# A ripple-attention and expert layer: quartered logits, expert groups spread over less of attention, POOL adds handed to DVE and 16 gathers moved ahead

**Trace summary.** How to read it: one execution, slowest core, us unless ns; L and a number is a source line. 1 busy time by engine, 2 the same in 40 slices (tenths; PEclk the granted TensorE clock), 3 DMA queues, 4 the chain that set the end, 5 groups by cost and what they waited for, 6 DMA issues and landing times. The chain is left out here.

```text
span 1356.9 us, 23035 instructions
## 1 busy us (share of the span) xinstructions
PE 1033.6 (76%) x7312; PEld 752.9 (55%) x7312; DVE 1118.9 (82%) x1935; ACT 539.3 (40%) x1055; POOL 527.2 (39%) x399
## 2 busy tenths in 40 slices
PE   5657783282099988885789889898989998377776
PEld 4546673162044577772466667676767665265554
DVE  7889998898969689996888888888878888377776
ACT  4389992333446633331133233333333323233332
POOL 0100000000010777734544344444434434777775
PEclk9869997596589999998899999999999999588888
DMA  8448787896940245533476767686767774477664
GB/s 279 176 168 271 226 258 266 290 327 206 342 152 1 100 151 181 178 114 111 137 231 198 231 197 236 193 242 188 235 204 228 221 242 135 134 215 211 210 213 151
DMA packets 245976, 272.96 MB, mean 201 GB/s; under 512 B 22129, under 2 KB 229234, under 8 KB 242802
## 3 DMA queue, kind: packets, MB, share of 16 engines
q1 hardware_dynamic: 195810, 191.27, 44.9%
q10 hardware_dynamic: 37776, 46.80, 9.9%
q0 software_dynamic: 12288, 33.57, 7.8%
HBM read 170.63 MB, written 100.93 MB: 200 GB/s over the span
## 5 line engine op out<-in xcount | busy, mean ns | idle before, releaser
L1787 POOL TENSOR_TENSOR j_acc<-j_acc,j_pr 128x1024 f32<-128x1024 f32 x80 | 190.4, 2380 | 12.7 <-DVEq L1856 1.5
L1667 PEld LDWEIGHTS j_hp<-j_xT,j_wa 128*128 128x128 f32 x1280 | 155.1, 192 | 9.6 <-issue 4.8
L1667 PE MATMUL j_hp<-j_xT,j_wa 128*128 128x128 f32 x1280 | 156.0, 275 | 1.8 <-ACT j_xT L1728 1.2
L1940 POOL DMA_INDIRECT m_gt<-slots_out,GIDX x128 | 139.9, 1093 | 41.4 <-issue 38.7
L1167 POOL DMA_INDIRECT slots_in<-g_xr,SIDX x108 | 119.1, 1103 | 65.4 <-issue 64.1
L1692 PE MATMUL j_slot<-V,SH 128*128 128x512 f32 x224 | 114.4, 631 | 22.0 <-DVE j_pr L1848 18.0
L1692 PE MATMUL j_slot<-K,SH 128*128 128x512 f32 x224 | 113.3, 622 | 22.9 <-DVE j_prod L1817 14.0
L1825 DVE TENSOR_REDUCE j_sc<-j_prod 128x32 f32<-128x1024 f32 x104 | 127.7, 1228 | 3.6
L1138 POOL IOTA h_ie<- 128x32 f32 x1 | 0.2, 158 | 328.2 <-POOLq L89 328.2
L1787 POOL TENSOR_TENSOR j_acc<-j_pr 128x1024 f32<-128x1024 f32 x8 | 18.8, 2350 | 270.3 <-DVEq L1856 270.3
L1741 ACT COPY j_ob<-j_op 128x512 f32<-128x512 f32 x80 | 46.9, 586 | 160.1 <-PE j_op L1679 160.0
(11 more groups left out here) (306 smaller groups left out, 2431.1 us busy)
## 6 DMA issues: line engine op xcount, KB each, us to landing
j_wa<-in_L_ffn_W_dram SPq DMA_DIRECT2D x320, 128.0 KB, 2.2
slots_in<-zero SPq DMA_DIRECT2D x20, 1024.0 KB, 11.2
j_xs<-slots_in SPq DMA_DIRECT2D x80, 256.0 KB, 3.3
j_wb<-in_L_ffn_W_dram SPq DMA_DIRECT2D x160, 128.0 KB, 2.6
slots_out<-j_ob ACTq DMA_DIRECT2D x80, 256.0 KB, 3.0
v_powers<-c_v SPq DMA_DIRECT2D x16, 1024.0 KB, 4.0
e_table<-v_powers SPq DMA_DIRECT2D x32, 512.0 KB, 6.7
c_table<-padded_taps SPq DMA_DIRECT2D x26, 512.0 KB, 5.5
```

Of the source, the lines that this page charges most:

```text
L1667: last = pe.matmul(hp[b][:, i, own], WA[b][:, t, i, d, :], xT[b][:, d, own], start=(d == 0), stop=(d == KD - 1))
L1787: pool.tensor_tensor(dst, first[:], PR[n % NPR][:], ALU.add).then_inc(folded, 1)
L1940: pool.indirect_dma_start(gt[b][:, n, :], None, o_dram, bass.IndirectOffsetOnAxis(GIDX[:, j, n:n + 1], 0)).then_inc(got[b], 16)
```

**Starting point.**

| what | value |
|---|---|
| median of three executions | 1348.43 us (1341.66 to 1358.72) |
| the profiled execution, its own time | 1358.66 us |
| span of its trace | 1356.9 us |
| busy share of the span: PE, DVE, ACT, POOL | 76%, 82%, 40%, 39% |
| POOL gathers in the last stage, L1940 | 128, mean 1093 ns, 139.9 us busy and 41.4 us idle before them |
| DVE idle before the sums at L2037, released by the gathers' DMA | 43.1 us |
| POOL adds, L1787 | 88, mean 2380 ns (80 of them) and 2350 ns |
| chain that ended last | POOL 8%, issue 5%, all else 0% of the span |

**Task.**

```python
# attention: 8 heads of 32 features; offsets 0, 1, 2, 4, ... 2048
sc = jnp.einsum('bhsd,bhskd->bhsk', qh, kg) / np.sqrt(d)     # kg: keys `offset` tokens back
sc = jnp.where(valid[None, None], sc, -jnp.inf)
w = jax.nn.softmax(sc, axis=-1)
tele = jnp.einsum('bhsk,bhskd->bhsd', w, vg)                 # sum of 13 weighed values
h = (tele + conv_h + low).transpose(0, 2, 1, 3).reshape(b, s, c)
return x + h @ Wo
...
# experts
scores = jax.nn.softmax(xf @ Wg, axis=-1)                    # logits: 4096 tokens x 32 experts
weights, indices = jax.lax.top_k(scores, TOP_K)              # TOP_K = 4
for e in range(E):
    xg = xf[tok]                                             # tokens of expert e
    out = swiglu(xg, W1[e], W2[e], W3[e]) * w[:, None]
    y = y.at[tok].add(out)
...
x = x + s * _silu(y + z)                                     # z: the shared expert
```

**Change tried.** The logits are computed in four quarters of eight tiles, each quarter on its own 32 of 128 partitions, by four times as many matmuls; eight transposes replace 32, and the order of the logits in the two banks changes with them. The plan of the expert groups ends a quarter of a head's steps earlier. In the last head POOL adds the first six products; DVE adds the last seven and then POOL's sum. POOL then waits for the last groups' outputs in DRAM and issues the gathers of the first four tiles inside the attention stage; their buffers are those of the expert weights, which are dead by then. The last stage's gathers begin at tile 4.

```diff
+LQ = P // NE
...
-        LT = k.sb("f_lt", [NE, NJ, P])
-        lgt = [k.ps(f"f_lgt{b}", [NE, NJ, P // NBK]) for b in range(2)]
+        LT = k.sb("f_lt", [P, NJ // LQ, P])
+        lgt = [k.ps(f"f_lgt{b}", [P, NJ // LQ, P // NBK]) for b in range(2)]
...
-                        last = pe.matmul(lgt[i % 2][:], WG[:, d, :], XT[:, d, :, block_columns(i)],
-                                         start=(d == 0), stop=(d == D // P - 1))
+                        for q in range(LQ):
+                            js = slice(q * NJ // LQ, (q + 1) * NJ // LQ)
+                            last = pe.matmul(lgt[i % 2][q * NE:(q + 1) * NE, :, :], WG[:, d, :], XT[:, d, js, block_columns(i)],
+                                             start=(d == 0), stop=(d == D // P - 1))
...
-                for j in range(NJ):
-                    last = pe.transpose(LG[j // (NJ // 2)][:, j % (NJ // 2) * NE:(j % (NJ // 2) + 1) * NE], LT[:, j, :],
-                                        ident[0:NE, 0:NE])
+                for j in range(NJ // LQ):
+                    last = pe.transpose(LG[j // LQ][:, j % LQ * P:(j % LQ + 1) * P], LT[:, j, :], ident[:])
...
-        lg = [bank[n][:].rearrange("p (j e) -> p j e", e=NE) for n in range(2)]
+        lg = [bank[n][:].rearrange("p (j q e) -> p q j e", q=LQ, e=NE) for n in range(2)]
...
+                def logits_of(j):
+
+                    q, m = j // (NJ // LQ), j % (NJ // LQ)
+                    return lg[m // LQ][:, q, m % LQ, :]
...
-                        ve.max(M8[:, j, :], lg[n][:, j % (NJ // 2), :])
+                        ve.max(M8[:, j, :], logits_of(j))
...
+                def by_bank(a):
+                    return a.rearrange("p (q n j) e -> p n q j e", q=LQ, n=2)
...
-                    own = slice(n * NJ // 2, (n + 1) * NJ // 2)
-                    link(ve.tensor_tensor(E[:, own, :], lg[n], top[:, own, :].to_broadcast([P, NJ // 2, NE]), ALU.subtract))
+                    link(ve.tensor_tensor(by_bank(E)[:, n], lg[n], by_bank(top)[:, n].to_broadcast([P, LQ, LQ, NE]),
+                                          ALU.subtract))
...
+    BY_DVE = 7
...
-    START, END = 44.0, elapsed(STEPS * NH - 1)
+    START, END = 44.0, elapsed(STEPS * NH - 1 - STEPS // 4)
...
-        WA = [k.sb(f"j_wa{b}", [P, 2, 2, KD, HM]) for b in range(2)]
-        WB = [k.sb(f"j_wb{r}", [P, 2, D]) for r in range(RING)]
+        WA = [GT0[b][:].rearrange("p n d -> p (n d)").rearrange("p (t i k m) -> p t i k m", t=2, i=2, k=KD) for b in range(2)]
+        WB = [GT0[2 + r // 2][:, 2 * (r % 2):2 * (r % 2) + 2, :] for r in range(RING)]
...
-                    for i in range(1, NO):
+                    for i in range(1, NO if h < NH - 1 else NO - BY_DVE):
...
+                pool.wait_ge(o_ready, NGR)
+                for b in range(2):
+                    pool.wait_ge(stored[b], 8 * NGR)
+                for j in range(RING):
+                    for n in range(TOPK):
+                        pool.indirect_dma_start(GT0[j][:, n, :], None, o_dram,
+                                                bass.IndirectOffsetOnAxis(GIDX[:, j, n:n + 1], 0)).then_inc(got[j], 16)
...
-                            ve.wait_ge(folded, (NO - 1) * (old // NO) + max(1, old % NO))
+                            by_pool = NO - 1 if old < NO * (NH - 1) else NO - BY_DVE - 1
+                            ve.wait_ge(folded, (NO - 1) * (old // NO) + max(1, min(old % NO, by_pool)))
...
+                        if h == NH - 1 and pos == NO - BY_DVE + 1:
+                            link(ve.tensor_tensor(prod[:], PR[(i - 1) % NPR][:], dst[:], ALU.add))
+                        elif h == NH - 1 and pos > NO - BY_DVE + 1:
+                            link(ve.tensor_tensor(prod[:], prod[:], dst[:], ALU.add))
+                ve.wait_ge(folded, (NO - 1) * NH - BY_DVE)
+                for hf in range(2):
+                    ve.tensor_tensor(K[:, NH - 1, columns(hf), :], acc[:, columns(hf), :], prod[:, columns(hf), :], ALU.add)
...
-        gt = [k.sb(f"m_gt{b}", [P, TOPK, D]) for b in ring]
...
-                for j in range(NJ):
+                for j in range(RING, NJ):
                     b = j % RING
-                    if j >= RING:
-
-                        pool.wait_ge(got[b], 16 * TOPK * (j // RING))
-                        pool.wait_ge(f_ready, j - RING + 1)
+                    pool.wait_ge(got[b], 16 * TOPK * (j // RING))
+                    pool.wait_ge(f_ready, j - RING + 1)
                     for n in range(TOPK):
...
+            GT0, got = [l1.sb(f"GT{b}", [P, TOPK, D]) for b in range(RING)], [l1.sem(f"got{b}") for b in range(RING)]
```

More of the change, by code:

```diff
@@ L1370, in _ @@
                     for j in own:
-                        ve.max(M8[:, j, :], lg[n][:, j % (NJ // 2), :])
+                        ve.max(M8[:, j, :], logits_of(j))
                     ve.drain()
                     for j in own:
-                        ve.max_index(I8[:, j, :], M8[:, j, :], lg[n][:, j % (NJ // 2), :])
+                        ve.max_index(I8[:, j, :], M8[:, j, :], logits_of(j))
                 ve.drain()
@@ L1509, in _, with stage_experts_and_attention @@
                     ve.tensor_copy(KVB[q, m, P + h % 4:P + h % 4 + 1], kv[m][q, P:P + 1])
-def stage_experts_and_attention(nc, w1, w2, w3, xn1_dram, xs_dram, o_dram, ident, SIDX, SH, MASK, EXP, Q, K, V):
+def stage_experts_and_attention(nc, w1, w2, w3, xn1_dram, xs_dram, o_dram, ident, SIDX, GIDX, SH, MASK, EXP, Q, K, V, GT0, got):
     KD = D // P
@@ L1857, in _, with stage_mix1 @@
                         gates(STEPS * h + NO + pos)
-def stage_mix1(nc, w_o, xn1_dram, x1_dram, z_dram, o_dram, conv_dram, ident, Q, K, KVB, WK, GIDX, out):
+                        if h == NH - 1 and pos == NO - BY_DVE + 1:
[5 more added lines that the diff above has]
+                    ve.tensor_tensor(K[:, NH - 1, columns(hf), :], acc[:, columns(hf), :], prod[:, columns(hf), :], ALU.add)
+def stage_mix1(nc, w_o, xn1_dram, x1_dram, z_dram, o_dram, conv_dram, ident, Q, K, KVB, WK, GIDX, gt, got, out):
     KD = D // P
@@ L1887, in stage_mix1 @@
         wo_in, cT_in = k.sem("m_wo_in"), [k.sem(f"m_cT_in{b}") for b in ring]
-        rows_in, got = [k.sem(f"m_rows_in{b}") for b in ring], [k.sem(f"m_got{b}") for b in ring]
+        rows_in = [k.sem(f"m_rows_in{b}") for b in ring]
         vl, stored = k.sem("m_vl"), [k.sem(f"m_stored{b}") for b in two]
@@ L2149, in gated_s4d_then_ripple_moe @@
             logits.stack.close()
-            stage_experts_and_attention(nc, w1, w2, w3, xn1_dram, xs_dram, o_dram, ident, SIDX, SH, MASK, EXP, Q, K, V)
-            stage_mix1(nc, w_o, xn1_dram, x1_dram, z_dram, o_dram, conv_dram, ident, Q, K, KVB, WK, GIDX,
-                       out)
+            GT0, got = [l1.sb(f"GT{b}", [P, TOPK, D]) for b in range(RING)], [l1.sem(f"got{b}") for b in range(RING)]
+            stage_experts_and_attention(nc, w1, w2, w3, xn1_dram, xs_dram, o_dram, ident, SIDX, GIDX, SH, MASK, EXP, Q, K, V, GT0, got)
+            stage_mix1(nc, w_o, xn1_dram, x1_dram, z_dram, o_dram, conv_dram, ident, Q, K, KVB, WK, GIDX, GT0, got, out)
 _INS = ['L0_attn_x', 'L0_attn_log_A_real', 'L0_attn_A_imag', 'L0_attn_C_re', 'L0_attn_C_im', 'L0_attn_log_dt',
```

**Outcome.** Change in run time: -1.1%.

The changed kernel takes 1342.94 us (median of 13, 1331.27 to 1350.64) and the kernel before, timed beside it, 1355.82 us (1341.66 to 1363.13). The ratio is 0.9894, 95% interval 0.9862 to 0.9926: 14 us faster, between 10 and 19, on 1355.82. The profiled execution took 1337.24 us, its span is 1335.4 us.

What follows compares the result with a forecast made beforehand. POOL's late adds were taken to bound attention's end and its gathers, 1.36 us each, the last stage. About 6 us net there, 1 from transposes and 2 from copies gave about 9 us: 1339 us, range 1327 to 1352.

Steps and rivals of the forecast that it cites:

- The logits: Before routing: 32 transposes becoming 8 worth about 1 us, shorter copies perhaps another 2 us, the logits' matmuls no gain.
- four times as many matmuls of a quarter the length give no gain: Logits on PE: the matmuls become four times as many and a quarter as long, so they save nothing.
- The copies: Logits' blocks: each copy shrinks from 0.68 us to about 0.35 on 128 partitions, perhaps 2 us over eight blocks.
- The stage's start: End of attention: POOL's sixteen gathers end near 1170, DVE near 1164, so the last stage starts some 4.3 us later.
- the slower outcome: Attention's gathers cost 1.7 us each, last stage 10 us late, denser expert groups delay DVE's products: ends near 1354 us.
- The seventeenth gather: Last stage: it waits only for tile 0's buffer, 11.7 us after the stage's start instead of 21.7, gaining 10 us.
- The other 28 tiles keep their pace: Last stage, the tiles after the four gathered ahead: their pace stays as before, no gain.
- the 6 us that the prediction gave this part: Early gathers in attention: 10 us gained at the seventeenth gather, less 4.3 for the later stage start, about 6 us net.

**Why the prediction was right in its range and wrong in its terms.**

The prediction gave 1339 us, 9 us less than before, and the kernel became 14 us faster (10 to 19). The logits brought three times what it gave them, and a second step, that the last tiles keep their pace, was wrong too. That the time itself, 1342.94 us, lies only 4 us from the forecast is luck: the gain was forecast some 5 us too small, and counted from 1348.43 us, the median of three executions, where the thirteen beside the change have 1355.82.

**The logits: the term that failed, and the main cause.** The prediction granted them 3 us, for shorter transposes and copies, and held that four times as many matmuls of a quarter the length give no gain. That last step failed. With the quartered logits alone the kernel before became 10 us faster (ratio 0.9929, 0.9898 to 0.9959), and its trace shows 9.2 us less between the normalisation and routing. A block's logits took 1.90 us on PE and its transposes 1.09, and the blocks followed each other every 2.86 us: PE was what this loop waited for, which the profile of before showed. In quarters on four groups of 32 columns, each with its own 32 output partitions, the logits take 0.64 us. The same sixteen matmuls all on one group took 1.93 us, and from the normalisation to routing that kernel's trace has 31.4 us, against 31.95 before and 22.72 with the change. So neither the shorter matmuls nor their number matter: the four groups work at the same time. The logits have only 32 experts, and with 32 of 128 columns in use three quarters of the array had stood idle. The Trainium skill states this in "TensorEngine Tiling (Array Packing)", sections "Theoretical Speedup" and "Key Properties": a small dimension of at most 32 allows up to four tiles, which run matmuls in parallel. The trace agrees, with 1.90 / 0.65 = 2.9 times.

The copies belong to it, in a way that the prediction did not see. Of the 0.98 us by which a block became shorter, an estimate from the traces gives 0.61 to the matmuls, the time that DVE idled for them in each block of the kernel before, and the remaining 0.37 to DVE's copy, 0.39 us shorter in a loop that DVE now bounds. So over the loop the copies are worth roughly the 2 us that the prediction gave them, but only because PE had first stopped being the limit. No run separates the two, since the quarters bring the wider copies with them. From the start of the last copy to the first MAX8, where the transposes lie, the change has 3.3 us instead of 4.6.

**The stage's start: right in kind.** The prediction had POOL's sixteen gathers outlast DVE's adds, and the last stage start 4.3 us later. The trace shows DVE at its end at 1159.42 and the gathers until 1165.25. From the last head's far weights POOL was through after 37.7 us, where the prediction's figures give 37.5 (1170 less 1132.5), but the barrier behind it took 3.5 us instead of 1.9, so the stage started 6.3 us later. The gathers took 1.34 us each, close to the 1.36 of the forecast; the slower outcome that it named, with 1.7 us each, did not come.

**The seventeenth gather: right, a little small.** It was to come 11.7 us after the stage's start instead of 21.7, the time at which DVE releases the first buffer (counted from the stage's first gather, 0.7 us behind its first instruction). It came 8.6 us after the first instruction instead of 22.5. The release in the kernel before had itself been late: DVE idled 4.57 us for tile 0's gathers, which are now there ahead.

**"The other 28 tiles keep their pace": wrong.** From the seventeenth gather to the end the change's trace has 158.0 us and that of before 167.0. In three kernels with the early gathers it is 156.4 to 162.0 us, in four without them and with DVE's operations unchanged (before among them) 163.7 to 167.0. In the pair it is the gathers themselves that became shorter: the 112 of these tiles average 1025 ns instead of 1099, 8.3 us in all. With the early gathers alone taken out of the change the kernel became 10 us slower by the ratios (0.9969 against 0.9894), where the trace's 4.8 us up to the seventeenth gather are only half.

**What was given back.** Without the logits the change gains 5 us (ratio 0.9963, 0.9928 to 0.9998), though its early gathers alone account for 10 by the ratios. That is close to the 6 us that the prediction gave this part, in part by luck: the faster last tiles, which it did not expect (9.0 us in the pair of traces), make up for what it did not count. The other 5 us would go to what the gathers need, a plan that ends early and adds on DVE. This is not shown clear of the noise: with the logits, the plan and the adds but late gathers the ratio is 0.9969, with the logits alone 0.9929, and the intervals overlap. The plan serves the gathers: with the old plan POOL waited 10.5 us for the last group's store and the kernel was 4 us slower by the ratios (0.9926 against 0.9894, intervals that overlap). What the denser plan costs in attention itself, 3.9 us in the pair of traces, is within the spread of traces of one plan and stays open.

**What to carry to other kernels.**

Ask of a matmul how many of the array's columns it fills before taking its time as given: with 32 outputs, four pieces on four column groups took a third of the time. Where PE bounds the loop that comes off until another engine bounds it: here 0.98 us of the 1.25 saved in each block. An early start of a queue is worth what ends last behind it, so follow it past its barrier to the first instruction that had to wait. And where two engines run in lockstep, a delay that falls in the same place in every tile is worth looking for in the profile: the same operation 0.2 us into a gather went with 1.44 us and 0.77 us into it with 0.95.

**What the runs showed that was not expected.**

Gathers that POOL issues are lengthened by certain DVE operations, depending on when these start. From a timeline of the kernel before, POOL and DVE:

```profile
1222.05 1.44 POOL L1940 DMA_INDIRECT m_gt<-slots_out,GIDX  x1 [0.30 <-issue]
1222.25 0.42 DVE L2078 SCALAR_TENSOR_TENSOR m_th<-m_th,m_z 128x256 f32<-128x256 f32 x1
...
1223.65 0.42 DVE L2043 SCALAR_TENSOR_TENSOR m_fq<-Q,m_ex 128x256 f32<-128x256 f32 x1
1223.79 1.09 POOL L1940 DMA_INDIRECT m_gt<-slots_out,GIDX  x1 [0.30 <-issue]
...
1225.19 0.95 POOL L1940 DMA_INDIRECT m_gt<-slots_out,GIDX  x1 [0.30 <-issue]
...
1225.43 0.48 DVE L2037 SCALAR_TENSOR_TENSOR m_z<-m_gt,WK,m_z 128x256 f32<-128x256 f32 x1 [1.29 <-DMA m_gt<-slots_out,GIDX]
```

A gather takes 0.95 us, also where DVE begins a sum into m_z within it (the one at 1225.19, with the sum at 1225.43). The one at 1222.05, in which the gate operation starts after 0.20 us, takes 1.44, and that at 1223.79, behind the start of the features operation, 1.09. In the kernel before all 27 gate operations between 1190 and 1345 us that fall in a gather start 0.09 to 0.31 us into it, and those gathers take 1.33 to 1.55 us. With the change:

```profile
1224.81 1.16 POOL L1964 DMA_INDIRECT GT<-slots_out,GIDX  x1 [0.30 <-issue]
...
1225.46 0.42 DVE L2102 SCALAR_TENSOR_TENSOR m_th<-m_th,m_z 128x256 f32<-128x256 f32 x1
...
1226.27 0.94 POOL L1964 DMA_INDIRECT GT<-slots_out,GIDX  x1 [0.30 <-issue]
```

The gate operation at 1225.46 starts 0.65 us into its gather, which takes 1.16; the next is not lengthened at all. Of the 28 gate operations that fall in a gather 15 start late in it (0.65 to 0.84 us), and none of those gathers takes more than 1.16 us. With both constants read from SBUF the kernel before gained 5 us (0.9963), and a gather with the gate operation 0.31 us into it took 1.22 instead of 1.55. That DVE's operation holds the gather is thus shown.

Which operation holds it can be read from where the gather ends. In the last stage of the kernel before 62 gathers take more than 1.0 us, with the change 38, and with the constants from SBUF 64. Every one of them ends 0.81 to 0.83 us after the end of a DVE operation with two inputs in SBUF, the core's own memory, that had started before the gather or in its first 0.32 us. The gather at 1222.05 ends at 1223.49, and the gate operation in it had ended at 1222.67; the one at 1223.79 ends at 1224.88, and the features operation had ended at 1224.07. Why half the tiles leave the lockstep once the first four are gathered ahead is only argued: in those tiles DVE starts with data at hand, and so at another phase. The early gathers are not the only way there: the kernel with the logits' matmuls cut on the same columns, which has none, shows 7 such late gate operations, where the kernel before has none.

The Trainium skill, in "SBUF — State Buffer", section "Who interferes with whom", states that a DVE instruction with two SBUF inputs contends with a GpSimd instruction that reads SBUF. The traces agree: the operations with which the long gathers end all have two such inputs, while 14 gathers of the change that start under an operation whose second input lies in PSUM, where matmuls leave their results, take 0.94 to 0.95 us. When the operation starts counts as well. A sum into m_z, with two such inputs, leaves the gather at 0.95 us when it starts 0.24 us into it (1225.43), and one that starts 0.15 us before its gather (at 1192.31 in the kernel before) goes with 1.16. So does the form. In the kernel before the gate operation follows such a sum at once, and the gather ends 0.82 us after the gate operation; with the constant from SBUF it ends 0.82 us after the sum. Why the form makes that difference is open.
